# Four attention passes over a graph: the 11 tiles of highest degree by masked dense products

### What does this kernel compute?

```python
h = x @ Wn + bn
for l in range(4):
    Q, K, V = h @ WQ[l] + bQ[l], h @ WK[l] + bK[l], h @ WV[l] + bV[l]
    scores = jnp.sum(Q[dst] * K[src], axis=-1) * scale
    seg_max = jax.ops.segment_max(scores, dst, num_segments=n)
    e = jnp.exp(scores - seg_max[dst])
    attn = e / jax.ops.segment_sum(e, dst, num_segments=n)[dst]
    messages = jax.ops.segment_sum(attn[:, None] * V[src], dst, num_segments=n)
    h = _layernorm(h + messages @ WO[l] + bO[l], ln_g[l], ln_b[l])
out = h @ Wout + bout
```

### What does the change do?

Eleven tiles (`DENSE`) leave the loop over the list. For each of them, in each pass, TensorE multiplies the 128 queries with all 6272 node rows, VectorE adds a mask (2^100 where there is no edge, minus the log of the count where there are several, 0 where there is one) and takes the minimum, ScalarE takes the powers, TensorE turns them and multiplies them with the node rows. A tile's work is in seven units of 896 nodes and is done within one turn, the first eleven turns of a pass having one tile each. In the order of TensorE and ScalarE all seven units stand ahead of both groups' columns; VectorE's parts are placed among its columns (`MASK_AT`, `TAKE_AT`). The masks lie in DRAM: cleared during `histogram`, their places found in `take_nodes` and written there by one indirect DMA per list column of the eleven tiles. Where the degrees allow it, the loop begins behind the whole turns that these tiles' columns fill. The sort's steps are spread over 17 turns of each of the four passes instead of 22 of three.

```diff
+DENSE = 11
+DCAP = 40
+UNIT = 7
+UNITS = T // UNIT
+UW = UNIT * P
+LEAST_DENSE = 18
-TURNS = 22
+TURNS = 17
+MASK_AT = ((0, 8), (0, 10), (0, 13), (1, 1), (1, 5), (1, 10), (1, 14))
+TAKE_AT = ((0, 15), (1, 2), (1, 6), (1, 11), (1, 15), (1, S), (1, S + 1))
...
 def histogram(...)
+                for t in range(DENSE):
+                    act.dma_start(k.masks_d[t * P * NPAD:(t + 1) * P * NPAD]..., k.unmasked[:]...).then_inc(k.cleared["masks"], 16)
...
 def edge_pass(...): sync
+                    def mask(i, u):
+                        r = u % 2
+                        sp.wait_ge(m["power_ps"], i * (2 * UNITS) + (2 if u < 2 else 2 * u))
+                        sp.dma_start(masked[r][:], masks_of[ds(i, 1), :, u * UW:(u + 1) * UW]...).then_inc(loaded_masks[r], 16)
+                    if mode == "attend":
+                        for h, (t0, t1) in enumerate(((0, 24), (24, T))):
+                            sp.dma_start(k.x1[:, t0:t1, 0:P], table_d[t0 * P:t1 * P]...).then_inc(m[f"x_loaded{h}"], 16)
...
 tensor
+                        if dense_too:
+                            count_earlier(i)
+                            turn_queries(i)
+                            scores(i, 0)
+                            for u in range(UNITS):
+                                if u + 1 < UNITS:
+                                    scores(i, u + 1)
+                                turn_powers(i, u, 0)
+                                if u:
+                                    dense_sums(i, u - 1, 1)
+                                turn_powers(i, u, 1)
+                                dense_sums(i, u, 0)
+                            dense_sums(i, UNITS - 1, 1)
+                            add_columns(i, 0, load_words(i, 0), range(S))
+                            place(i)
+                            add_columns(i, 1, load_words(i, 1), range(S))
+                            return
...
 scalar
+                        if dense_too:
+                            act.wait_ge(m["asked_ps"], i + 1)
+                            act.copy(asked_t[:], sum_ps[:, 256:256 + P]).then_inc(m["asked_t"], 1)
+                            dense_powers(i, 0)
+                            for u in range(UNITS):
+                                powers_over(i, u, 0)
+                                if u + 1 < UNITS:
+                                    dense_powers(i, u + 1)
+                                powers_over(i, u, 1)
+                            powers(i, 0)
+                            weigh_columns(i, 0, range(S))
+                            powers(i, 1)
+                            weigh_columns(i, 1, range(S))
+                            return
...
 vector
+                    def mask_scores(i, u):
+                        dve.wait_ge(m["dense_ps"], i * UNITS + (u + 1))
+                        dve.wait_ge(loaded_masks[u % 2], ...)
+                        dve.tensor_tensor_reduce(masked[u % 2][:], dense_ps[...][:, 0:UW], masked[u % 2][:],
+                                                 1.0, least[:, u:u + 1], ALU.add, ALU.min, least[:, u + 1:u + 2]).then_inc(m["masked"], 1)
...
 def take_nodes(...): vector, for each of the 11 tiles
+                    own(dve.tensor_tensor(same[:], ...mine [P, DCAP, DCAP]..., ALU.is_equal))
+                    own(dve.tensor_tensor(same[:], same[:], earlier[:], ALU.mult))
+                    own(dve.tensor_reduce(many[:, ds(column, DCAP)], same[:], AX.X, ALU.add))
...
 gpsimd
+                n = pool.value_load(dn.turns[0:1, 0:1], min_val=1, max_val=DCOLS // S)
+                with pool.Fori(0, n) as i:
+                    for q in range(2):
+                        pool.wait_ge(m["addressed"], i * 2 + (q + 1))
+                        for c in range(CH):
+                            pool.indirect_dma_start(k.masks_d, bass.IndirectOffsetOnAxis(idx[q][:, c:c + 1], 0), val[q][:, c:c + 1], None
+                                                    ).then_inc(scat[q], 16)
```

More of the change, by code:

```diff
@@ L1792, in edge_pass @@
         late_word = buf(nc, s, "late_word", [1, 1], I32)
-        nothing = buf(nc, s, "nothing", [P, W], BF16)
-        total = psum(nc, s, "ps_total", [P, 2, 3, 512], F32)
+        nothing = buf(nc, s, "nothing", [P, W if mode == "attend" else HW], BF16)
+        if mode == "attend":
+            side = psum(nc, s, "ps_total", [P, 2, 512], F32)
+            total = side[:, :, 0:3 * W].rearrange("p q (a w) -> p q a w", w=W)
+            xt = k.acc[:, 0:T, P + 1:2 * P + 1]
+            masked = [buf(nc, s, f"dense_masked{r}", [P, UW]) for r in range(2)]
+            power_t = [buf(nc, s, f"dense_power_t{h}", [P, 4, P]) for h in range(2)]
+            asked = buf(nc, s, "dense_asked", [P, P])
+            asked_t = buf(nc, s, "dense_asked_t", [P, P])
+            least = buf(nc, s, "dense_least", [P, UNITS + 1])
+            shrink = buf(nc, s, "dense_shrink", [P, UNITS])
+            dense = buf(nc, s, "dense_rows", [P, P + 1])
+            dense_ps = psum(nc, s, "dense_scores", [P, 2, 512], F32)
+            power_ps = psum(nc, s, "dense_turned", [P, 512], F32)
+            sum_ps = psum(nc, s, "dense_sums", [P, 512], F32)
+            loaded_masks = [m["mask0"], m["mask1"]]
+            masks_of = k.masks_d[0:DSPARE].rearrange("(t p c) r -> t p (c r)", p=P, c=NPAD)
+        else:
+            total = psum(nc, s, "ps_total", [P, 2, 3, 512], F32)
         if sort is not None:
@@ L1859, in _, with body @@
                 def _(sp):
-                    def body(i, sorting):
+                    def mask(i, u):
+                        r = u % 2
+                        sp.wait_ge(m["power_ps"], i * (2 * UNITS) + (2 if u < 2 else 2 * u))
+                        sp.dma_start(masked[r][:], masks_of[ds(i, 1), :, u * UW:(u + 1) * UW].rearrange("a p c -> (a p) c")
+                                     ).then_inc(loaded_masks[r], 16)
+                    if mode == "attend":
+                        for h, (t0, t1) in enumerate(((0, 24), (24, T))):
+                            sp.dma_start(k.x1[:, t0:t1, 0:P], table_d[t0 * P:t1 * P].rearrange("(t p) c -> p t c", p=P)
+                                         ).then_inc(m[f"x_loaded{h}"], 16)
+                    def body(i, sorting, dense_too):
                         for q in range(2):
                             g = e * (2 * EPOCH) + (i * 2 + q)
+                            if dn is not None:
+                                g = nc.s_assert_within(g + ahead, 0, NG - 1, skip_runtime_bounds_check_because=
+                                                       "the groups ahead and those of the loop are together those of the list")
                             sp.wait_ge(read[q], i * 2 + 2)
@@ L1869, in body @@
                                          ).then_inc(listed[q], 16)
+                            if dense_too:
+                                for u in range(2 * q, (2, UNITS)[q]):
+                                    mask(i, u)
                     turns(sp, body)
@@ new lines, in add_columns @@
+                    def add_columns(i, q, loaded, columns):
+                        for j in columns:
+                            if j % 2 == 0:
+                                if mode == "heads":
+                                    pe.wait_ge(m["routed"], (i * 2 + q) * B + (j // 2 + 1))
+                                else:
+                                    pe.wait_ge(m["weighted"], (i * 2 + (q + 2)) * B + (j // 2 + 1))
+                            part = pe.snap(within(step_of(loaded, j), 2))
+                            mm = pe.matmul(total[:, q, ds(part, 1), 0:W].rearrange("p a w -> p (a w)"), k.ident[:], wide[:, j % WS, :],
+                                           start=False, stop=True, skip_group_check=True)
+                            if mode == "heads" and j % 2 == 1:
+                                mm.then_inc(m["block_summed"], 1)
+                        if mode == "attend" and columns[-1] == S - 1:
+                            mm.then_inc(m["summed"], 1)
@@ new lines, in turn_powers @@
+                    def turn_powers(i, u, h):
+                        if h == 0:
+                            pe.wait_ge(m["dense_power"], i * UNITS + (u + 1))
+                        pe.wait_ge(m["power_t"], i * (2 * UNITS) + (2 * u + h + 1))
+                        for j in range((4, UNIT - 4)[h]):
+                            c = 4 * h + j
+                            mm = pe.transpose(power_ps[:, j * P:(j + 1) * P], masked[u % 2][:, c * P:(c + 1) * P], k.ident[:])
+                        mm.then_inc(m["power_ps"], 1)
@@ L1929, in body @@
                                 (count_earlier, place)[q](i)
[L1930 to L1949, removed]
+                            add_columns(i, q, load_words(i, q), range(S))
+                    if mode == "attend":
+                        for n in range(XGROUPS):
+                            if n == 0 or n == 6:
+                                pe.wait_ge(m[f"x_loaded{n // 6}"], 16)
```

(39 more changed lines are left out.)

287 lines of the change are left out of this document (253 added, 34 removed).

### What did one profiled run look like?

How to read it: one execution, slowest core, us unless ns; L and a number is a source line. 1 busy time by engine, 2 the same in 40 slices (tenths; PEclk the granted TensorE clock), 3 DMA queues, 4 the chain that set the end, 5 groups by cost and what they waited for, 6 DMA issues and landing times. The chain is left out here.

```text
span 7570.7 us, 121015 instructions
## 1 busy us (share of the span) xinstructions
PE 3912.9 (52%) x24204; PEld 3510.7 (46%) x24205; DVE 4170.6 (55%) x14321; ACT 2392.0 (32%) x7269; POOL 5157.6 (68%) x5423
## 2 busy tenths in 40 slices
PE   5434444344444344444443333344555554998999
PEld 4224444344444344344443332332433332998998
DVE  7455555445655446555433333355777775776665
ACT  0212222232222232222232222222555553555111
POOL 0367777757777757777757777735777773776777
PEclk9556666666666676666666666667777775999999
DMA  1321111111111111111111111113333332332332
GB/s 23 93 56 53 53 54 54 54 40 53 54 54 53 54 39 53 54 53 54 54 41 54 55 54 55 54 44 102 105 105 105 105 105 69 113 95 79 102 96 83
DMA packets 385600, 506.86 MB, mean 67 GB/s; under 512 B 226048, under 2 KB 268134, under 8 KB 385093
## 3 DMA queue, kind: packets, MB, share of 16 engines
q0 software_dynamic: 187584, 413.36, 19.2%
q1 hardware_dynamic: 185854, 85.70, 4.4%
q10 hardware_dynamic: 11978, 5.55, 0.3%
HBM read 451.35 MB, written 52.84 MB: 67 GB/s over the span
## 5 line engine op out<-in xcount | busy, mean ns | idle before, releaser
L1884 POOL DMA_INDIRECT rows<-table_d,meta x3200 | 3030.1, 947 | 1014.4 <-issue 899.3
L1944 PE MATMUL ps_total<-weighted_rows,ident 128*128 128x129 f32 (+1 forms) x8000 | 1744.0, 398 | 2261.2 <-ACT weighted_rows L1967 1779.3
L1944 PEld LDWEIGHTS ps_total<-weighted_rows,ident 128*128 128x128 f32 x8000 | 1564.2, 276 | 2439.5 <-issue 2327.0
L2095 DVE SCALAR_TENSOR_TENSOR prod<-rows,q_rows 128x129 f32<-128x129 f32 x3200 | 924.2, 294 | 1947.9 <-DMA rows<-table_d,meta 1356.5
L1961 ACT ACTIVATE power<-expo 128x17 f32<-128x17 f32 x200 | 43.6, 218 | 3016.2 <-DVEq L2128 3016.2
L1967 ACT ACTIVATE weighted_rows<-rows,power 128x129 f32<-128x129 f32 x3200 | 959.4, 389 | 6.5
L1884 POOL DMA_INDIRECT rows<-pairs_d,meta x800 | 774.3, 968 | 257.8 <-issue 243.5
L1978 ACT ACTIVATE weighted_rows<-once_weighted,of_relation 128x136 f32<-128x136 f32 x1600 | 486.0, 393 | 194.0 <-DVE once_weighted L2147 190.1
L1477 POOL DMA_INDIRECT tile_rows<-made_d,tile_halves x441 | 417.4, 946 | 146.1 <-issue 134.1
L1477 POOL DMA_INDIRECT tile_rows<-table_d,tile_halves x441 | 417.3, 946 | 146.1 <-issue 133.8
L1921 PE MATMUL sort_made<-sort_to_slot,sort_to_tile 128*98 128x80 f32 x2112 | 351.6, 363 | 283.7 <-DVEq L2069 283.7
(11 more groups left out here) (622 smaller groups left out, 6554.0 us busy)
## 6 DMA issues: line engine op xcount, KB each, us to landing
rows<-table_d,meta POOLq DMA_INDIRECT x3200, 2.5
src_store<-near_window_d SPq DMA_DIRECT2D x50, 384.0 KB
near_window<-near_window_d SPq DMA_DIRECT2D x48, 384.0 KB, 3.6
rows<-pairs_d,meta POOLq DMA_INDIRECT x800, 2.8
meta<-list_in_d SPq DMA_DIRECT2D x250, 32.0 KB
tile_rows<-table_d,tile_halves POOLq DMA_INDIRECT x441, 2.5
tile_rows<-made_d,tile_halves POOLq DMA_INDIRECT x441, 2.5
words<-words_in_d SPq DMA_DIRECT2D x250, 0.0 KB
```

The lines of the kernel that those rows point to most:

```text
L1884: pool.indirect_dma_start(rows[q][:, j, 0:width], None, table_d, bass.IndirectOffsetOnAxis(meta[q][:, j, number:number + 1], 0)).then_inc( ...
L1944: mm = pe.matmul(total[:, q, ds(part, 1), 0:W].rearrange("p a w -> p (a w)"), k.ident[:], wide[:, j % WS, :], start=False, stop=True, skip ...
L2095: own(dve.scalar_tensor_tensor(prod[:, j, :], rows[q][:, j, :], -1.0, asked, ALU.mult, ALU.mult, accum_out=score[:, j, :]))
```

### What were the times without the change?

| what | value |
|---|---|
| median of the runs | 7572.04 us |
| the profiled execution, its own time | 7572.18 us |
| its span | 7570.7 us |
| mean granted TensorE clock | 0.719 |
| TensorE busy | 3912.9 us (52%) |
| VectorE busy | 4170.6 us (55%) |
| ScalarE busy | 2392.0 us (32%) |
| GpSimd busy | 5157.6 us (68%) |
| first and last gather of the four attention passes | 486.9 and 4923.7 us |

### What did the forecast say?

Gathers were taken to set the pace of the attention passes, with dense turns set by order. Passes save about 300 us (1137 - 750 - 80), masks cost 390: net +90 us and some for collisions, 7680 us, range 7470 to 7880.

### What happened to the run time?

Run time went up by 7.4%.

The kernel after took 8128.68 us (median of 8 runs, 8115.14 to 8154.17) against 7571.54 us, a ratio of 1.0741 (95% interval 1.0727 to 1.0754): 557 us slower. Its profiled execution has a span of 8143.9 us, 573 us above that of before. The runs of one kernel spread over up to 39 us here, so a difference of 25 us between two kernels is hardly more than noise.

What follows compares the result with a forecast made beforehand.

Steps and rivals of the forecast that it cites:

- The side: Whole kernel: slower with chance 0.67, faster by over 0.2% 0.28, within 0.2% 0.05.
- The 7450 us named for a turn at full clock: Attention passes: if TensorE stays at full clock and a dense turn takes 52.5 us, 220 us more are saved.
- The gain of the shorter list: Attention passes: 7 of 25 turns dropped in each pass, 28 x 40.6, about 1137 us saved.
- The dense turn: Attention passes, turns with a dense tile: 57.5 us each, 52.5 us at least; 44 turns cost 750 us more.
- its first term: Dense turn: gathers of 41 us stand first in series, ahead of the last unit and the sixteen weighings.
- The tail of that sum: Dense turn, after the gathers: last unit 5 us and sixteen weighings 6.2 us before the next gather.
- VectorE's load: Dense turn: 11 us added to 24 busy and some 7 us of waits, about the gathers' time.
- The order behind the last unit: Dense turn: ScalarE weighs group 0 only after the last unit's powers; the next gather waits; 52.5 us at least.
- TensorE partly at the low clock: Dense turn: with this and VectorE late, 57.5 us taken; the tile's products 33 us at full clock, 61 at half.
- The setup at 390 us: Outside the passes, making masks: scatters 320 us, VectorE's tile loop 50 us exposed, schedule words and clearing 20 us.
- Loading and turning x at 80 us: Attention passes: loading and turning x costs 20 us a pass, 80 us in all.

### Why was the prediction wrong?

The forecast was 7680 us, within 7470 to 7880; it came to 8129 us. The side was right, the size was not. The 7450 us named for a turn at full clock lay below the stated range itself.

- **The main cause of the 557 us**: a setup of 424 us ahead of the first pass that runs beside nothing, attention passes that pay it nothing back (4077 us from first to last gather, 4084 us before), because a dense turn takes 66 to 67 us, 25 us above a plain one, and 156 us between and behind the passes. With all dense work left out of the turns the kernel took 7027 us, so the tiles cost 1102 us; the seven turns saved in each pass are worth 1104 us.
- **The gain of the shorter list** (28 turns of 40.6 us, 1137 us): nearly right, 1104 us. It counted a scatter of the sort in every turn dropped, but the sort's steps do not get fewer. Plain turns still take about 40.6 us.
- **The dense turn was put at 57.5 us** (gathers 41 us, a last unit of 5 us and sixteen weighings of 6.2 us in series, 52.5 us at least, with some lateness of VectorE and some time at the low clock). This is the step that failed most: the turn took 66.1 us in the first pass and 66.7 us in the mean of all four, so 44 turns cost about 380 to 400 us more than forecast. Wrong was its first term, that the last unit follows the gathers at 41 us. Even in a turn with the clock at 0.95 the last mask comes at 52 us, in a chain of its own: VectorE begins its columns 10.6 us behind the gathers, comes to its first mask at 20.6 us, and each of six units then takes 5.2 us around a ring of VectorE's mask and add and TensorE's sums and scores, with VectorE's own columns and sort steps and the load of the next mask between. With half of the gathers left out of these turns the time did not fall (8154 us), so they are off the path; with one VectorE step of 1.09 us added to each unit it rose by 402 us, the whole length of the steps and their waits.
- **The tail of that sum** (11.2 us from the last unit to the next gather): 11.8 us in the turn read, but this was partly luck. The gather did not wait for the sixteen weighings; it waited for its list, which is loaded only after TensorE has read group 0's words behind its last sums.
- **VectorE's load was compared with the gathers' time** (11 us added, 24 busy, 7 us of waits, "about the gathers' time"): the busy time was right (33.4 us in the turn), but busy time does not show who waits for whom. VectorE stood idle for 30 of 63.7 us, at waits for TensorE and at the head of the turn, and was on the path all the same; between two of the masks it was busy for 9.31 of 10.08 us.
- **The order behind the last unit** was forecast as a cost: right in kind. Moving group 0's columns among the units alone took nothing off (8155 us), for the ring then grew by 2 us a unit; joined with the scores ahead of the sums it gave 175 us (7954 us), where the scores first alone gave 70 us. Neither brings the turn near 52.5 us.
- **TensorE partly at the low clock** in dense turns: right. The clock was granted at 0.89 through the dense turns of the first pass. Turns at 0.96 took 63.4 us, those at 0.85 about 68 us, and the mean was 66.7 us, so the clock explains about 3 us of a turn. A turn at 0.96 is still 6 us longer than the 57.5 us forecast and 11 us longer than the 52.5 us that full clock was to bring.
- **The setup at 390 us** (256 scatters 320, tile loop 50 exposed, the rest 20): close, it was 424 us, with 328 us of scatters. With 240 scatters fewer the first gather came 312 us earlier. VectorE's loop takes 7.9 us a tile, 87 us in all, where 70 were taken. 14 us of the 424 are the first load of x, which the forecast had elsewhere.
- **Loading and turning x at 80 us**: the load, issued ahead of each pass's first list, holds the first gather back by some 13 us, about 54 us in all.
- **Left out altogether**: the layer turns. The change gives their marks product 2 rows instead of 128, and with the last one they grew by some 115 us in the traces; with 128 rows again the kernel took 8043 us, 86 us less. The Trainium skill, page "TensorE: Matmul & The Clock Gate", section "Why this matters for your kernels", has a product of 32 rows taking the time of one of 128. The trace does not agree for 2 rows between products of 128: a tile's three products took 1.87 us at half clock where three of 128 rows took 1.28 us, and 1.06 us at full clock against 0.67 us, and the measurement decides.

What stays open: why the granted clock differs between turns with the same work; how much of a turn the load of the masks holds, which no run took out; whether an earlier place for group 0's columns would give more.

### What carries over to other kernels?

Work that is added to a turn whose pace another engine sets becomes the pace itself once it is a chain of round trips: count the round trips and what stands between them on each engine in order, not the busy times. A reordering that takes one wait away can look useless until the wait beside it goes too, so test the pair before dropping either. Do not judge a loop by one of its turns: here turns with the same work took from 63.3 to 68.9 us. And read a diff to its last line: a product cut from 128 rows to 2 in another stage cost 86 us.

### What did the runs show of the hardware?

- A float32 product of 2 rows between products of 128 rows is not cheaper but dearer. Its group of three took 1.87 us instead of 1.28 us at half clock, and 1.06 us instead of 0.67 us at full clock, with idle of 0.22 to 0.23 us ahead of the weight loads on both sides of it at half clock:

```profile
1958.91 0.50 PEld L2765 LDWEIGHTS lt_sum<-add,sums 2*128 2x128 f32 x2 [0.23 <-issue]
1959.63 0.50 PEld L2766 LDWEIGHTS lt_sum<-wvo,lt_at 128*128 128x128 f32 x2 [0.22 <-issue]
```

- With such products in the stream the granted clock stayed at 0.50, the 1.2 GHz level, for 26 us in which TensorE was recorded busy for 23.6 us; with 128-row products and the same busy time (23.5 us) it was granted at 0.81. Busy time in the records alone does not tell which level comes.
- In a loop whose turns have the same work the clock differed from turn to turn: behind an idle time of 3.38 us, a wait for VectorE, TensorE went on at the low level, and behind one of 3.30 us at the same place of another turn at the high one.
- A scatter of one 4-byte element per partition costs GpSimd as much as a gather of 512-byte rows: 972 ns against 947 ns, 1.28 us from one to the next.
- At the head of a dense turn, where the kernel has nothing but register reads for it, VectorE stood still for 5.7 us. No run changed these reads.
